# Retention and ternary feed-forward on one core: how block states are summed, how the work of GpSimd and ScalarE is ordered, and when x is loaded

### Which function is being tuned?

```python
xn = layernorm(x)
q, k, v = xn @ Wq, xn @ Wk, xn @ Wv            # 8 heads of 16
# retention in chunks of 64 tokens, per head, gamma = 1 - 2**(-5 - head):
attn = (q_c @ k_c.T) * D                       # D: gamma**(i - j), causal
o = attn @ v_c + (q_c * decay_q) @ S           # S: state carried from chunk to chunk
S = gamma**64 * S + (k_c * decay_k).T @ v_c
attention = o @ Wo
# feed-forward with ternary weights:
h = xn @ (tern(w_fc) * scale).T + gate * (xn @ v.T @ fast_b.T @ u.T)
ffn = relu(h)**2 @ (tern(w_proj) * scale).T
out = x + attention + ffn
```

### What was edited?

The three additions become one scan: the mask writes the states into PSUM in the order of a row of eight blocks for each element, a scan along it that a table of ones and zeros restarts at every eighth place sums them, and ScalarE puts the sums back in the order of blocks. GpSimd spreads the next batch's q between the second and the third low square and no longer behind the fourth. ScalarE takes the root of the variance ahead of the last square, and the buffers of the normalisation are doubled. All of x is loaded in the front. In the front some work moves: w2 and wo are copied by ScalarE, wo is scaled by GpSimd, and the statistics of batch 2 come earlier. All engines but TensorE run the middle batches without a loop. Each result is stored when it is ready, with no load ahead of it in the queue.

```diff
-def over_batches_ahead(engine, body):
-
-    with engine.Fori(0, NB // 2 - 2) as half:
-        body(Batch(half, 1), True)
-        body(Batch(half, 2), True)
-    body(Batch(NB // 2 - 2, 1), True)
-    body(Batch(NB // 2 - 2, 2), False)
+def batch(index):
+    return Batch(index // 2, index % 2)
+
+
+def each_batch(body):
+
+    for index in range(1, NB - 1):
+        body(batch(index))
...
-        x_in = [sb(f"x_in{p}", [P, NT, D]) for p in range(2)]
+        x_in = sb("x_in", [P, NB, NT, D])
...
-        sums_of = [sb(f"sums_of{k}", [P, PAD + NBLK, GW]) for k in (1, 2, 4, 8)]
+
+        sums_in_turn = sb("sums_in_turn", [P, GW * NBLK])
+        restart = sb("restart", [P, GW * NBLK])
+        state_sums = sb("state_sums", [P, NBLK, GW])
...
+        masked_states = ps_out[:, 0, 0:GW * NBLK]
...
+            sync.dma_start(x_in[:, 2], x_of(2)).then_inc(x_loaded[2], 16)
+            sync.dma_start(x_in[:, EARLY:], x_tok[:, EARLY * SEQ:].rearrange(
+                "p (b t d) -> p b t d", t=NT, d=D)).then_inc(x_rest_loaded, 16)
             sync.dma_start(resid[:], x_feat).then_inc(resid_loaded, 16)
 
-            def load_x(b):
-
-                sync.wait_ge(xn_ready, b.count(1, -1))
-                sync.dma_start(x_in[b.parity][:], x_of(b.index)).then_inc(x_loaded[b.parity], 16)
-
             def store(b):
-                sync.wait_ge(y_free, b.count(1, 2))
-                cols = bass.ds(b.index * SEQ, SEQ)
+                cols = slice(b.index * SEQ, (b.index + 1) * SEQ)
                 sync.dma_start(out_feat[:, cols], resid[:, cols]).then_inc(out_stored, 16)
 
-            def body(b, loads):
-                if loads:
-                    load_x(b.step(2))
-                store(b.step(-1))
-
-            load_x(first.step(2))
-            with sync.Fori(0, 2) as half:
-                body(Batch(half, 1), True)
-                body(Batch(half, 2), True)
-            body(Batch(2, 1), True)
-            body(Batch(2, 2), False)
-            body(last, False)
+            for index in range(NB - 1):
+                sync.wait_ge(y_free, batch(index).count(1, 2))
+                store(batch(index))
...
+            nc.gpsimd.memset(restart[:], 1.0).then_inc(restart_ready, 1)
+            pool.wait_ge(restart_ready, 1)
+            nc.gpsimd.memset(restart[:, 0:GW * NBLK:NBLK], 0.0).then_inc(restart_ready, 1)
 
...
+            pool.wait_ge(inverse_ready, 1)
+            nc.gpsimd.tensor_scalar(wo_scaled[:], wo_in, inv_scale2[:], None, ALU.mult).then_inc(wo_ready, 1)
...
             def body(b):
-                for f in range(NF):
-                    low_square(b, f)
+                low_square(b, 0)
+                low_square(b, 1)
                 spread_q(b.step(1))
-
-            low_square(first, 0)
-            low_square(first, 1)
+                low_square(b, 2)
+                low_square(b, 3)
+
+
             spread_q(first.step(1))
-            low_square(first, 2)
-            low_square(first, 3)
-            over_batches(pool, body)
+            for f in range(NF):
+                low_square(first, f)
+            each_batch(body)
...
+            def order_states(b):
+                act.wait_ge(state_summed, b.count(1, 1))
+                nc.scalar.activation(state_sums[:], sums_in_turn[:].rearrange("p (e b) -> p b e", b=NBLK),
+                                     ACT.Copy).then_inc(state_ready, 1)
...
+            act.wait_ge(proj_turned, 1)
+            nc.scalar.activation(w2[:], ps_score[:, 1].rearrange("p (t d) -> p t d", d=D), ACT.Copy).then_inc(w2_copied, 1)
+            act.wait_ge(wo_turned, 1)
+            nc.scalar.activation(wo_full[:], ps_y[:, 0:D], ACT.Copy)
+            nc.scalar.activation(wo_hi[:], ps_y[:, 0:D], ACT.Copy).then_inc(wo_rounded, 1)
             high_square(first, 0)
             high_square(first, 1)
+            copy_k(first.step(1))
+            copy_k_tok(first.step(1), 0)
+            copy_k_tok(first.step(1), 1)
             take_square(first, 2)
-            copy_k(first.step(1))
-            root(first.step(2))
-            copy_k_tok(first.step(1), 0)
-            take_square(first, 3)
-            copy_k_tok(first.step(1), 1)
             high_square(first, 2)
-            high_square(first, 3)
             take_relu(first.step(1), 0)
             take_relu(first.step(1), 1)
-
-            def body(b, ahead):
+            take_square(first, 3)
+            high_square(first, 3)
+
+            def body(b):
+                order_states(b.step(-1))
                 for f in range(2):
                     take_square(b, f)
                     high_square(b, f)
                 take_relu(b, 2)
                 take_relu(b, 3)
                 round_xn(b.step(1))
-                for f in range(2, NF):
-                    take_square(b, f)
-                    high_square(b, f)
-                if ahead:
+                take_square(b, 2)
+                high_square(b, 2)
+                if b.index + 2 < NB:
                     root(b.step(2))
+                take_square(b, 3)
+                high_square(b, 3)
...
-            def take_states(b):
+            def sum_states(b):
 
                 dve.wait_ge(state_done, b.count(1, 1))
+                if b is not first:
+
+                    dve.wait_ge(o_lo_ready, b.count(1, 0))
                 nc.vector.tensor_tensor(
-                    sums_of[0][:, PAD:].rearrange("p (t r) e -> p t r e", r=ROWS),
+                    masked_states.rearrange("p (e t r) -> p t r e", t=NT, r=ROWS),
                     state_bank.rearrange("p r (t e) -> p t r e", e=GW),
                     pair_mask.unsqueeze(1).unsqueeze(1).broadcast_to([P, NT, ROWS, GW]),
-                    ALU.mult).then_inc(state_step, 1)
-
-            def add_states(b, k):
-                dve.wait_ge(state_step, b.count(3, k + 1))
-                nc.vector.tensor_tensor(
-                    sums_of[k + 1][:, PAD:-1], sums_of[k][:, PAD:-1], sums_of[k][:, PAD - 2 ** k:-1 - 2 ** k],
-                    ALU.add).then_inc(state_step if k < 2 else state_ready, 1)
+                    ALU.mult).then_inc(state_masked, 1)
+                dve.wait_ge(state_masked, b.count(1, 1))
+
+                if b is not first:
+                    dve.wait_ge(state_ready, b.count(1, 0))
+                nc.vector.tensor_tensor_scan(sums_in_turn[:], restart[:], masked_states, 0.0, ALU.mult,
+                                             ALU.add).then_inc(state_summed, 1)
...
+            dve.wait_ge(proj_step, 1)
+            nc.vector.reciprocal(inv_scale2[:], scale[:, NF:]).then_inc(inverse_ready, 1)
             ternary(2)
             ternary(3)
-            after = first.step(1)
+            after, second = first.step(1), first.step(2)
             statistics(after)
-            statistics_done(after)
             variance(after)
             dve.wait_ge(w1_rounded, 1)
             nc.vector.tensor_tensor(w1_lo[:], ps_w1, w1_hi[:].bitcast(F32), ALU.subtract).then_inc(w1_split, 1)
+            statistics(second)
             dve.wait_ge(zeroed, ZEROED)
             take_v(first, 0)
-            inverse_root(after, 0)
             take_v(first, 1)
-            for step in range(1, 4):
-                inverse_root(after, step)
+            variance(second)
+            inverse_root(after)
             normalise(after)
 
 
-            for g in MASK_ORDER:
+            for g in FIRST_MASK_ORDER:
                 mask_scores(first, g)
-            dve.wait_ge(proj_step, 1)
-            nc.vector.reciprocal(inv_scale2[:], scale[:, NF:]).then_inc(inverse_ready, 1)
-            dve.wait_ge(inverse_ready, 1)
-            nc.vector.tensor_scalar(wo_scaled[:], wo_in, inv_scale2[:], None, ALU.mult).then_inc(wo_ready, 1)
-            dve.wait_ge(proj_turned, 1)
-            nc.vector.tensor_copy(w2[:], ps_score[:, 1].rearrange("p (t d) -> p t d", d=D)).then_inc(w2_copied, 1)
+            inverse_root(second)
             low_xn(after)
-            dve.wait_ge(wo_turned, 1)
-            nc.vector.tensor_copy(wo_full[:], ps_y[:, 0:D])
-            nc.vector.tensor_copy(wo_hi[:], ps_y[:, 0:D]).then_inc(wo_rounded, 1)
-            statistics(first.step(2))
+            normalise(second)
             decay_q(after)
             dve.wait_ge(wo_rounded, 1)
             nc.vector.tensor_tensor(wo_lo[:], ps_y[:, 0:D], wo_hi[:].bitcast(F32), ALU.subtract).then_inc(y_free, 1)
-            statistics_done(first.step(2))
-            variance(first.step(2))
-            take_states(first)
+            dve.wait_ge(restart_ready, 2)
+            sum_states(first)
             take_v(after, 0)
-            for step in range(4):
-                inverse_root(first.step(2), step)
             take_v(after, 1)
-            normalise(first.step(2))
-            for k in range(3):
-                add_states(first, k)
             dve.wait_ge(resid_loaded, 16)
 
-            def body(b, ahead):
+            def body(b):
```

(108 more changed lines are left out.)

### What did one profiled run look like?

The page is one execution under the profiler, slowest core; times in us unless marked ns, Lnnn a source line. Parts: engine busy times, 40 slices in busy tenths (PEclk is TensorE's granted clock), DMA queues, the critical chain, the costliest instruction groups (busy, mean ns, idle before and its releaser), DMA issues.

```text
span 138.5 us, 6560 instructions
## 1 busy us (share of the span) xinstructions
PE 121.7 (88%) x2876; PEld 93.6 (68%) x2876; DVE 98.4 (71%) x264; ACT 80.3 (58%) x155; POOL 63.8 (46%) x60
## 2 busy tenths in 40 slices
PE   5959999585999949979997999799979999999792
PEld 4426857372688637857885888588858878777680
DVE  0788889899987771696968796978597815670642
ACT  3175496495724826617962696359734983790610
POOL 7099507585154170722771376146615564373000
PEclk9999999977779977999999999999999999999999
DMA  4877720000000500004000400040002000200022
GB/s 83 284 204 303 317 78 5 0 5 0 0 7 0 154 2 5 5 0 146 6 0 0 131 20 0 0 125 27 2 0 76 0 0 0 80 0 5 5 75 82
DMA packets 3358, 7.72 MB, mean 56 GB/s; under 512 B 384, under 2 KB 896, under 8 KB 3216
## 3 DMA queue, kind: packets, MB, share of 16 engines
q1 hardware_dynamic: 2880, 7.01, 15.8%
q10 hardware_dynamic: 464, 0.50, 1.1%
HBM read 5.42 MB, written 2.10 MB: 54 GB/s over the span
## 4 chain that ended last, share of the span: by engine, by line
PE 47%; DVE 23%; ACT 16%; issue 7%; DMA 5%; ACTq 0%; DVEq 0%
DVE xn L518 7%; ACT square L380 6%; PE ps_work L697 5%; PE ps_work L701 4%; PE ps_work L698 4%; ACT sq_hi L384 4%; PE ps_out L783 3%; DVE newton L505 3%; ACT square L375 3%; PE ps_score L811 3%; DMA x_in<-x_tok 3%; DMA po_in<-ffn_weights 2%; PE ps_score L751 2%; PE ps_score L812 2%; PE ps_score L815 2%
## 5 line engine op out<-in xcount | busy, mean ns | idle before, releaser
L326 POOL TENSOR_TENSOR sq_lo<-square,sq_hi 128x512 fp32r<-128x512 f32 x31 | 39.2, 1287 | 40.9 <-ACT sq_hi L384 40.9
L375 ACT ACTIVATE square<-ps_work 128x512 f32<-128x512 f32 x32 | 18.5, 595 | 8.3 <-PE ps_work L701 7.7
L543 DVE TENSOR_TENSOR scores<-ps_score,cst 128x512 f32<-128x512 f32 x32 | 19.8, 682 | 3.1 <-PE ps_score L751 3.1
L331 POOL TENSOR_TENSOR q_pair<-q_dec,cst 128x1024 f32<-128x1024 f32 x7 | 13.3, 1896 | 17.0 <-DVE q_dec L528 17.0
L384 ACT ACTIVATE sq_hi<-square 128x512 fp32r<-128x512 f32 x32 | 20.0, 632 | 0.9
L380 ACT ACTIVATE square<-square 128x512 f32<-128x512 f32 x32 | 19.9, 623 | 0.1
L697 PE MATMUL ps_work<-xn_hi,w_hi 128*128 128x512 f32 x32 | 14.6, 455 | 0.0
L701 PE MATMUL ps_work<-xn_lo,w_hi 128*128 128x512 f32 x32 | 13.6, 424 | 0.0
L698 PE MATMUL ps_work<-xn_hi,w_lo 128*128 128x512 f32 x32 | 13.5, 422 | 0.0
L811 PE MATMUL ps_score<-sq_hi,w 128*128 128x512 f32 x28 | 12.2, 436 | 0.0
L518 DVE TENSOR_SCALAR xn<-x_in,mean_var,rstd 128x128 f32<-128x128 f32 x32 | 11.9, 433 | 0.3
(11 more groups left out here) (128 smaller groups left out, 255.7 us busy)
## 6 DMA issues: line engine op xcount, KB each, us to landing
x_in<-x_tok SPq DMA_DIRECT2D x8, 256.0 KB, 3.5
resid<-x_feat SPq DMA_DIRECT2D x1, 2048.0 KB, 7.9
out_feat<-resid SPq DMA_DIRECT2D x7, 256.0 KB, 2.1
po_in<-ffn_weights SPq DMA_DIRECT2D x1, 320.0 KB, 3.4
fc_in<-ffn_weights SPq DMA_DIRECT2D x1, 256.0 KB, 4.0
q_table<-q_decay SPq DMA_DIRECT2D x1, 256.0 KB, 3.7
wqvk<-qvk_weights ACTq DMA_DIRECT2D x1, 192.0 KB, 4.2
cst<-const ACTq DMA_DIRECT2D x1, 129.0 KB, 4.2
```

Of the source, the lines that this page charges most:

```text
L326: nc.gpsimd.tensor_tensor(sq_lo[p][:, f, :], square[p][:, f, :], sq_hi[p][:, f, :].bitcast(F32), ALU.subtract).then_inc(lo_ready, 1)
L375: nc.scalar.activation(square[b.parity][:, f, :], ps_work[f % 2][:], ACT.Relu).then_inc(relu_ready, 1)
L543: nc.vector.tensor_tensor(scores[b.parity][:, g].rearrange("p t s i -> p (t s) i"), ps_score[:, g].rearrange("p (a i) -> p a i", i=BLK), c ...
```

### How long did it take before?

| | |
|---|---|
| time, median of 3 runs | 140.24 us (139.12 to 140.96) |
| profiled execution, its own time | 140.55 us |
| its span | 138.5 us |
| PE busy | 121.7 us (88%) |
| PE weight loads busy | 93.6 us (68%) |
| DVE busy | 98.4 us (71%) |
| ACT busy | 80.3 us (58%) |
| POOL busy | 63.8 us (46%) |

### What happened to the run time?

The edit saved 7.3% of the run time.

The changed kernel takes 129.99 us (median of 10 runs, 128.34 to 132.29) against 139.86 us of the kernel before in the same runs: a ratio of 0.9267 (95% interval 0.9219 to 0.9314). Times worked out from one trace are good to some 2 us.

What follows compares the result with a forecast made beforehand. TensorE was taken to bound the middle of the kernel. 140.2 - 3.6 - 5 = 131.6 us, given as 132.2 us since some of the front may return as new waits; range 129.3 to 135.8 us.

Steps and rivals of the forecast that it cites:

- The steady periods: TensorE's idle 0.92 us at its output product, waiting for o_lo, goes: about 0.9 us in each of four periods, 3.6 us.
- The root: In the batch bodies, the root ahead of the last square, with GpSimd's moved low squares, ends the 0.9 us wait.
- The first period: Behind the first output product: one of four periods to lose about 0.9 us of waiting.
- a stall of TensorE there unchanged: TensorE's own stall behind its first loop body, 2.18 us at 48.20, stays because its loop is unchanged.
- The front: Ahead of the middle: earlier statistics, handed-over w2 and wo, and earlier normalisation save an estimated 5 us, partly returned by ScalarE.
- the scan changes little: The scan, two DVE operations in place of four and one more on ScalarE, sets no period; no size given.
- The way to the other side: Fetching unrolled code stalls ScalarE, DVE or GpSimd: six stalls of 1.5 us, about 141 us; slower by over 2%: 0.02.

### Why was the prediction right, and where its steps missed?

**The outcome.** 132.2 us was forecast, between 129.3 and 135.8 us; the kernel takes 129.99 us against 139.86 us. The main cause is the order of GpSimd's work: in the batch bodies its last low squares no longer lie over the small DVE steps of the normalisation. With that order alone put back, the changed kernel takes 136.66 us, 6.7 us more; with that order alone in the kernel before, it takes 136.01 us, 3.5 us less than before (139.52 us in those runs). Those runs spread from 132.26 to 138.54 us, so this second size rests on the trace: its periods are 13.25 and not 14.17 us, which is 3.6 us over four waits. The second cause is a shorter DVE queue in the front, where the times say that either the scan or the moved work is enough; with both undone the changed kernel takes 134.62 us. The forecast was added up from 3.6 us for four waits and 5 us for the front; the waits were worth 3.8 us in the traces and the front 5.8 us. The rest of the 2.2 us by which the forecast was too high came, in the traces, mainly from the first period, where no gain but the wait was forecast.

**The steady periods: right.** The forecast was that newton, a product of four elements that took 1.09 us, is held off by GpSimd and that the 0.9 us wait of TensorE at each output product would go. Newton takes 0.16 us in the changed kernel, and three periods fell from 14.17 to 13.20 us. (The period without a wait was given as 13.26 us, from 103.23 to 116.49; the output product starts at 116.36, so it was 13.13 us, and that batch has no normalisation on DVE. The size of the term does not hang on it, as the wait itself was read as 0.92 us.) The trace with the order put back shows the holding directly: newton ends at 67.53 us where a low square of GpSimd ends at 67.51; rstd, the last of the four-element steps, takes 1.24 us and ends at 69.00 where the next low square ends at 68.97; the step between them, in GpSimd's gap, takes 0.16 us. The Trainium skill, SBUF — State Buffer, section "SBUF: two separate sides", says that DVE and GpSimd share a pair of ports under an exclusive lock for a whole instruction, which a DVE operation with two SBUF inputs needs against a GpSimd operation that reads SBUF; by that rule newton, rstd and the additions are held, and the traces agree.

**The root: right, with a share that was not forecast.** It was named beside GpSimd's order as a part of one gain of 0.9 us. GpSimd's order alone gives periods of 13.25 us in the kernel before, so there the root's place is worth at most 0.05 us a period. In the changed kernel, where ScalarE also orders the states for 0.67 us, the root put back gives periods of 13.87 us and 131.68 us in all. That the early root pays for the scan's extra work on ScalarE is the likely reading; it was not tried without the ordering.

**The first period: the term was too small.** 0.9 us was forecast for the period behind the first output product, with a stall of TensorE there unchanged (idle time in the first pass through its loop body, in which the profile shows it waiting for nothing). It fell by 3.0 us, from 17.95 to 14.91 us. The wait for o_lo (0.87 us) went as forecast. The stall itself was 2.18 us and is 1.51 us, and TensorE's granted clock, 0.90 on average in this period before, is 1.00 after: some 350 matmuls took 14.89 us before and 13.55 us after. So the stall stayed, if shorter, and what the clock loses behind it, about 1.4 us, was left out. The stall is not the same in every trace: there is none in the kernel before with GpSimd's new order, where TensorE's program is that of before and the period is 13.26 us, and it is 1.80 us with the front put back. With one trace of each kernel it stays open how much of the gain from stall and clock is the change's own.

**The front: the size was near, the reason was half.** 5 us were forecast from the moved work; the first output product came 5.8 us earlier. That the size came near is partly luck, since 5 us was an estimate without terms. As forecast, x of batch 2 is now normalised ahead of GpSimd's low squares (xn 1.11 us and not 4.07), and TensorE turns the next x at 29.25 and not at 34.89 us. Two things were missed. First, the step "the scan changes little" is wrong for the front once the moved work is undone. With the moved work undone and the scan kept, x is turned at 33.01, the first output product comes at 39.23 us and the kernel takes 130.27 us (that trace is of an execution of 132.89 us in which the clock fell); with the scan undone and the moved work kept, 29.23, 36.36 and 129.61 us; with both undone, 35.08, 42.67 and 134.62 us. So at the turning of x the moved work is worth 5.9 us alone and the scan 2.1 us alone, though by the medians either brings nearly all.

Second, TensorE's clock. Before, TensorE waited 2.07 us and 1.93 us in the front and then worked partly at the lower level (granted clock 0.85 between 20 and 42.77 us, the same matmuls 18.55 and not 15.35 us). Of these 3.2 us only the 1.5 us behind the turning of x could cost time (7.86 and not 6.39 us of work), and in the changed kernel a new wait of 1.32 us for o_lo takes nearly as much; the rest only shortened the wait for DVE. With both parts undone TensorE's matmuls up to the turning of x were 1.3 us shorter than in the kernel before, and x was turned no earlier. Before, the normalisation of batch 2 (4.07 us, held by GpSimd) and three additions stood ahead of the masks that TensorE waited for. To take away either the additions or the late normalisation shortens the DVE queue enough that the time is within 0.4 us of the changed kernel's. The earlier wait of 2.07 us is DVE's lateness too, as far as can be seen: in the kernels with the front put back TensorE waits 2.25 and 1.94 us at the same place, for DVE's copy of v.

**The way to the other side did not come.** Unrolled code on ScalarE, DVE and GpSimd could have stalled once a batch and led to about 141 us. No wait of that kind is in the bodies of these three engines in the changed trace, whose steady periods are 13.20 us with TensorE busy throughout.

**What stays open.** The early loads, the unrolled code, the stores and the doubled buffers of the normalisation were not tried alone. They and the root's place are the difference between the kernel before with GpSimd's new order (136.01 us) and the changed kernel with front and additions put back (134.62 us): 1.4 us between medians whose runs overlap.

### What carries over to other kernels?

A four-element operation that takes 1.09 us is a sign: look at what another engine does at the instant where it ends. Two engines that hold each other off should be ordered so that the long operations of one fall into the time in which the other waits or reads PSUM; that costs no instruction and was here worth 6.7 us in the finished kernel and, by the waits in the traces, 3.6 us alone. Do not add up what TensorE's clock cost as if it all lay on the path: 1.3 us of it in front of a wait for DVE cost nothing here (x was turned at 34.89 us with it and at 35.08 us without it). When several parts of a change shorten one queue, undo them one by one and together, since one by one each looks worth nothing (129.61 and 130.27 us beside 129.99 us) and together they are worth 4.6 us.

### What did the runs show of the hardware that was not expected?

Holding off depends on where the operands lie. Beside a running GpSimd operation the four masks, which read PSUM and a constant, take 2.48 us, as they do without one; the scan from PSUM and SBUF takes 0.69 us beside the spreading of q, and 0.69 us without it as well; but the three additions between SBUF tiles take 2.71 us and not 1.24 us, newton, a product of two SBUF tiles of four elements, up to 1.09 us and not 0.16 us, and xn, four scalings of 128x128 from SBUF to SBUF, 4.07 us and not 1.12 us. xn has one large input only, so a second SBUF input is not what makes it wait. The Trainium skill, SBUF — State Buffer, section "Who interferes with whom", has these cases: operations with two SBUF inputs contend with a GpSimd operation that reads SBUF, and those with at most one do not contend with GpSimd unless they run in a mode that uses both of DVE's ports, which tensor_scalar (xn) can enter. The traces agree with it for the additions, newton, the masks and the scan; xn is held, but the traces do not show in which mode it ran.

A longer DVE operation is not always a loss: additions held for 1.5 us changed neither the period nor the time, as DVE otherwise waits 1.69 us for TensorE's scores at that place.

TensorE's granted clock does not fall behind every wait of about 2 us. In the kernel before it fell to its lower level (1.2 GHz, a granted clock of 0.50) for about 3 us behind each of the waits of 2.07 and 1.93 us in the front, and again behind the stall of 2.18 us. With the root put back TensorE waited 2.33 us at its first output product, and the mean clock of that whole execution is 0.998; with front and additions put back it waited 1.94 us at 28.35, and the clock stayed at its upper level up to the next wait, of 3.33 us. What decides between the two is open.
